# Edge attributes' keys and values computed in the layer-0 gather stage; node and edge passes of a two-layer graph network rewritten around them

## The chip, the cores and the metric

One Trainium2 chip; the kernel runs on one core. The time is device microseconds of an execution, as the median of three runs: 4846.69 before the change (4842.74 to 4849.01).

## The reference

There are 100 000 nodes of 128 numbers, and 50 000 edges (src, dst, 64 attributes each), sorted by dst. All is f32. Layer 0 and layer 1 each end in a layer norm over a residual:

```python
# layer 0
agg = segment_sum(x[src], dst)
h = ((1 + eps) * x + agg) @ W1.T + b1
h = relu(gamma * (h - mean) * rsqrt(var + BN_EPS) + beta)      # mean, var over all nodes
x = layernorm(x + h @ W2.T + b2)
# layer 1, H = 8 heads of C = 16
q = x @ Wq + bq;  k = x @ Wk + bk;  v = x @ Wv + bv;  e = edge_attr @ We
logits = sum(q[dst] * (k[src] + e)) / sqrt(C)                  # per edge and head
alpha = softmax of logits over the edges of one dst
conv = segment_sum(alpha * (v[src] + e), dst) + x @ Wskip + bskip
h = layernorm(conv + x) * g1 + b1n
x = layernorm(x + layernorm(gelu(h @ Wf1 + bf1) @ Wf2 + bf2 + h) * g2 + b2n)
```

## The kernel before, in words

Edges are cut into 98 batches (NB) of 512 (T = 4 tiles of 128 partitions), nodes into 196 groups (NG) of 512. Every engine has a program of its own, written by hand; semaphores join them. `walk` unrolls U = 8 steps into the body of a hardware loop, with the first 16 and the last steps outside it, and `back(j, u, lag)` makes an engine work on the batch or group that lies `lag` steps back. So the order of instructions on each engine is what the code says, and an engine that waits holds up all that is written behind. SP, ScalarE (ACT) and POOL issue the DMAs, in program order too; POOL issues the indexed gathers and scatters, one per 128 rows.

The passes, one after the other:

- **Gather stage** (first half of `layer0_sums`, 37.6 to 556.8 us of the span). Per batch POOL gathers x[src] in four pieces (L332), PE turns the batch's dst (L682, l_spread), DVE compares it with dst to get a 0/1 matrix (L616, l_same), and PE multiplies it with the rows (L699), which sums rows of equal dst. ACT takes the sums out of PSUM and reloads them later; SP zeroes the two big arrays in between, a megabyte at a time (L156), and stores the sums (L490 and L491). Here too the weights are loaded and the tables for later are made.
- **Scatter and Gram pass** (556.8 to 1104 us). POOL writes the sums to their rows; PE accumulates what the batch norm needs.
- **Node pass** (`nodes0`, 1104 to 1845 us). Per group: DVE h = eps1 * x + agg; PE turns h (L1014); ACT copies it out; PE W1 (L1022); ACT relu; PE bias, x by an identity matrix, and W2 into one bank (L1044, L1032, L1035); DVE statistics and the small steps of the norm for two groups at a time; ACT and DVE apply it from PSUM; ACT stores x1. POOL meanwhile gathers the rows of x1 that each batch's dst needs (L1422) and stores them.
- **Edge pass** (`edges1`, 1845 to 3246 us). Per batch POOL gathers x1[src], SP loads the dst rows, the attributes with a column of ones (ea), and others. PE turns rows and attributes (L1381 to L1383), and ACT copies them out. PE makes q with its bias (L1044, L1355), and k and v each as the sum of a product with the rows and one with the attributes (L1358 with L1359, and L1411 with L1412; the biases bk and bv are in the row of ones). DVE multiplies q and k and sums by head (L1302, L1306); PE turns the logits (L1334); DVE takes running maxima over edges of one dst (L1278, L1281); PE turns dst again (L1369, e_wide) and DVE compares it (L1285); PE turns the maximum back (L1371, e_top into e_misc). DVE subtracts, ACT takes exp, DVE weights v (L1295); PE sums over equal dst (L1388) and the weights by themselves (L1389); DVE takes the reciprocal and divides (L1312, L1318), and POOL scatters (L327). The node's own product with Wskip runs alongside, for two groups per step (L1343, L1400). Names: e_misc is a PSUM bank with the turned logits, the turned maximum and the sums of the weights side by side.
- **Joins** (49 us) and the **last node pass** (`nodes1`, 3295 to 4849 us).

The DVE's part of one edge step, which later sections speak of, begins with the batch two steps back and ends with it, and has the batch one step back in between. The wait of PE ahead of the turned logits is

```python
pe.wait_ge(logit_ready, ib + 1)
if not isinstance(ib, int) or ib >= 1:
    pe.wait_ge(den_kept, ib)
pe.transpose(logitT_p, logit[:], ident[:]).then_inc(logitT_ready, 1)
```

## Time and profile before

| | us | note |
|---|---|---|
| median of three runs | 4846.69 | 4842.74 to 4849.01 |
| the profiled execution | 4851.09 | span 4849.3, granted TensorE clock 0.899 |
| PE busy | 4112.8 | 85% of the span |
| POOL busy | 3266.9 | 67% |
| DVE busy | 2625.7 | 54% |
| ACT busy | 2222.6 | 46% |
| DMA | 909.19 MB | 187 GB/s over the span |

Busy shares are means over passes with different limits, so they are to be read by pass. In the page's 40 slices of the span PE stands at 3 to 6 tenths in the first nine slices and at 9 nearly everywhere after them; the DMA engines are the other way round, 8 to 9 tenths first and 4 after.

### The profile page before, as it was taken

The numbers are of one execution on the slowest core, as the hardware profiler recorded it, in microseconds if no ns is written. First come the engines' busy times: TensorE is split into PE (matmuls) and PEld (weight loads), VectorE is DVE, ScalarE is ACT, GpSimd is POOL, SyncE is SP. The second block draws the span as 40 slices with busy tenths as digits, with TensorE's granted clock in tenths as the row PEclk, the third lists the DMA queues.
The fourth block names the chain that finished last, engine by engine and source line by source line (L and its number), as shares of the span: only waits on it lengthen the run. The fifth ranks groups of instructions, "written<-read, shape, count | busy, mean of one in ns | idle before, by whom it ended". The sixth has DMA issues, their size and how long they took to land. (4 is left out here: it accounts for less than half of the span.)

```text
span 4849.3 us, 80047 instructions
## 1 busy us (share of the span) xinstructions
PE 4112.8 (85%) x20730; PEld 2816.9 (58%) x20730; DVE 2625.7 (54%) x7878; ACT 2222.6 (46%) x4605; POOL 3266.9 (67%) x3295
## 2 busy tenths in 40 slices
PE   3545366668999996999999999967999999999997
PEld 2444255555555555888888888853444444444443
DVE  2211132226777761333333333336888898898997
ACT  0111000005666662333333333314888888888887
POOL 5777777773766765655555555536777777777777
PEclk8666577669999997999999999978999999999999
DMA  5988698877898984544444444423344343343442
GB/s 199 345 304 299 241 326 291 280 250 232 292 297 291 299 265 120 149 139 144 142 135 141 142 135 142 137 67 120 133 138 135 134 138 134 134 138 133 135 138 83
DMA packets 510493, 909.19 MB, mean 187 GB/s; under 512 B 134200, under 2 KB 147092, under 8 KB 510264
## 3 DMA queue, kind: packets, MB, share of 16 engines
q1 hardware_dynamic: 392670, 684.71, 42.4%
q0 software_dynamic: 71008, 143.16, 9.8%
q10 hardware_dynamic: 46586, 78.43, 4.7%
q8 instruction: 124, 2.03, 0.2%
q14 instruction: 105, 0.86, 0.1%
HBM read 555.84 MB, written 362.04 MB: 189 GB/s over the span
## 5 line engine op out<-in xcount | busy, mean ns | idle before, releaser
L332 POOL DMA_INDIRECT e_xs<-x,e_idx x392 | 416.7, 1063 | 444.3 <-issue 430.5
L779 POOL TENSOR_TENSOR n_norms_root<-n_norms_spread,half 128x12 f32<-128x12 f32 x205 | 467.9, 2282 | 355.4 <-DVE n_norms_spread L769 355.3
L1643 PE MATMUL n_lin_p<-n_hT,Wf_s 128*128 128x512 f32 x1568 | 704.9, 592 | 1.9 <-ACT n_hT L1665 1.9
L1623 PE MATMUL n_lin_p<-n_act_T,Wf_s 128*128 128x512 f32 x1568 | 703.3, 591 | 3.5 <-DVE n_wT L1699 3.5
L1679 ACT ACTIVATE n_act_T<-n_lin_p,bf_col 128x512 f32<-128x512 f32 (+1 forms) x784 | 537.8, 686 | 288.1 <-PE n_lin_p L1643 286.2
L1422 POOL DMA_INDIRECT n_xd<-x,idx_cols x392 | 425.7, 1086 | 253.5 <-POOLq L847 143.9
L332 POOL DMA_INDIRECT l_rows<-in_x,idx_cols x392 | 398.8, 1017 | 155.3 <-issue 152.9
L327 POOL DMA_INDIRECT agg<-e_att,e_idx x392 | 390.7, 997 | 151.7 <-issue 118.0
L720 PE MATMUL l_G<-l_h 128*128 128x129 f32 x1564 | 312.7, 371 | 204.1 <-DVE l_h L651 202.9
L327 POOL DMA_INDIRECT agg<-l_sums_back,idx_cols x392 | 400.6, 1022 | 119.5 <-issue 112.5
L1643 PEld LDWEIGHTS n_lin_p<-n_hT,Wf_s 128*128 128x128 f32 x1568 | 283.0, 191 | 283.8 <-issue 281.3
L1623 PEld LDWEIGHTS n_lin_p<-n_act_T,Wf_s 128*128 128x128 f32 x1568 | 282.3, 190 | 283.7 <-issue 279.5
L720 PEld LDWEIGHTS l_G<-l_h 128*128 128x128 f32 x1564 | 278.2, 271 | 238.8 <-DVE l_h L651 238.6
L699 PE MATMUL l_total<-l_rows,l_same 128*128 128x128 f32 x784 | 179.4, 402 | 266.6 <-issue 231.7
L961 ACT ACTIVATE n_hT<-n_turned 128x512 f32<-128x512 f32 x196 | 117.5, 599 | 605.3 <-PE n_turned L1014 551.0
L1285 DVE TENSOR_TENSOR e_same<-e_wide,e_dst_f 128x512 f32<-128x512 f32 x98 | 67.8, 692 | 577.4 <-PE e_wide L1369 577.4
L651 DVE SCALAR_TENSOR_TENSOR l_h<-l_x,eps,l_agg 128x512 f32<-128x512 f32 x196 | 147.3, 752 | 367.1 <-DMA l_agg<-agg 353.1
L699 PEld LDWEIGHTS l_total<-l_rows,l_same 128*128 128x128 f32 x784 | 155.9, 296 | 298.8 <-issue 264.9
L793 ACT ACTIVATE n_o<-n_res,n_norms_shift,n_norms_rstd 128x128 f32<-128x128 f32 (+1 forms) x782 | 323.9, 508 | 4.9 <-POOL n_norms_shift L785 4.9
L1772 POOL TENSOR_TENSOR n_wg<-n_wn,g_row 128x512 f32<-128x512 f32 x196 | 320.9, 1637 | 0.0
L616 DVE TENSOR_TENSOR l_same<-l_spread,dst_cols 128x512 f32<-128x512 f32 x98 | 67.8, 692 | 430.4 <-PE l_spread L682 424.6
L793 ACT ACTIVATE n_wn<-n_w_p,n_norms_shift,n_norms_rstd 128x128 f32<-128x128 f32 (+1 forms) x782 | 293.3, 461 | 6.3 <-POOL n_norms_shift L785 6.2
(244 smaller groups left out, 9409.9 us busy)
## 6 DMA issues: line engine op xcount, KB each, us to landing
n_agg<-agg SPq DMA_DIRECT2D x390, 256.0 KB, 3.5
agg<-zeros SPq DMA_DIRECT2D x50, 1000.0 KB, 5.4
x<-zeros SPq DMA_DIRECT2D x50, 1000.0 KB, 4.9
l_x<-in_x SPq DMA_DIRECT2D x195, 256.0 KB, 4.2
l_agg<-agg SPq DMA_DIRECT2D x195, 256.0 KB, 4.3
n_x<-in_x SPq DMA_DIRECT2D x195, 256.0 KB
x<-n_o ACTq DMA_DIRECT2D x195, 256.0 KB
e_x_rows<-x SPq DMA_DIRECT2D x195, 256.0 KB
```

Of the source, the lines that this page charges most:

```text
L327: return pool.indirect_dma_start(dram, bass.IndirectOffsetOnAxis(index, 0), rows, None, bounds_check=last_row, oob_is_err=False)
L332: return pool.indirect_dma_start(rows, None, dram, bass.IndirectOffsetOnAxis(index, 0), bounds_check=last_row)
L651: dve.scalar_tensor_tensor(out=h[0:p, s, 0:t, 0:D], in0=xs[0:p, u, 0:t], scalar=eps1[0:p], in1=ags[0:p, u, 0:t], op0=ALU.mult, op1=ALU.add ...
L699: mm = pe.matmul(cols(total[:, b % 2])[:, t, :], same[:, b % 2, t, :], rows[:, b % S, t, :], start=True, stop=True)
L720: mm = pe.matmul(G[:, 0:D + 1], h[0:p, u % S, c, 0:D], h[0:p, u % S, c, :], start=first, stop=last)
L779: pool.tensor_tensor(n.root[:, u], n.spread[:, u], by_kind(half), ALU.pow).then_inc(n.root_ready, 1)
L793: last = act.activation(to[0:p, c, :], y[0:p, c, :], ACT.Identity, bias=n.shift[0:p, ub, kind, c:c + 1], scale=n.rstd[0:p, ub, kind, c:c + 1])
L1422: return pool.indirect_dma_start(rows, None, dram, bass.IndirectOffsetOnAxis(index, 0), bounds_check=last_row, oob_is_err=False)
L1623: mm = pe.matmul(lin2_p[:, 0:t * p], Wf2_s[:, f, :], act_T[:, ub % 2, f, 0:t * p], start=(f == 0), stop=(f == F - 1))
L1643: pe.matmul(lin1_p[:, f, 0:t * p], Wf1_s[:, f * D:(f + 1) * D], hT[:, ub % S, 0:t * p], start=True, stop=True).then_inc(lin1_ready, 1)
L1679: act.activation(act_T[:, ub % 2, f, 0:t * p], lin1_p[:, f, 0:t * p], ACT.Gelu, bias=bf1_col[:, f:f + 1]).then_inc(gelu_ready, 1)
L1772: pool.tensor_tensor(wg[0:p, ub % 2, 0:t], wn[0:p, ub % 2, 0:t], g2_row[0:p, 0:t], ALU.mult).then_inc(wg_ready, 1)
```

## The change

1. In the gather stage each batch's attributes are loaded (SP), turned and multiplied with We for keys and values together (PE, 256 columns, with bk and bv); ACT and DVE copy one half each out of PSUM, and SP stores 512 KB to `kv_edge`. dst is stored as f32 rows (`dst_rows`). The buffers of the sums go from 12 and 16 to 8 and 12.
2. In the node pass x is no longer added by PE; DVE adds it into a buffer in SBUF (L990 of the changed kernel), from which statistics and norm are taken. The norm's small steps take four groups at a time, and the lags between engines are set anew.
3. In the edge pass the attributes are neither loaded nor turned; 512 KB of `kv_edge` are loaded per batch and added to k and v by DVE (L1407, L1391). q's bias is added by DVE as well (L1403) in place of ACT's copy. dst comes as a broadcast load, and PE doesn't turn it. The weights stand behind the values as 8 more columns, so that one product sums both (136 columns, three tiles in one bank and the fourth in e_misc), and reciprocal, copy and division come in two pieces.

The diff, cut to its core:

```diff
-SUMS = 12
-BACK = 16
+SUMS = 8
+BACK = 12
...
+                    if i < NB - 1:
+                        sp.dma_start(ea[:, i % S, :, 0:DE],
+                                     edge_attr[i * B:(i + 1) * B].rearrange("(t p) d -> p t d", p=P))\
+                          .then_inc(ea_in[i % S], 16)
...
+                def store_kv(i):
+                    sp.wait_ge(k_ready, i + 1)
+                    sp.wait_ge(v_ready, i + 1)
+                    sp.dma_start(kv_edge[i], kv[:, i % 2]).then_inc(kv_out[i % 2], 16)
...
+                    for b in ((0, 1, 2) if i == 0 else (i + 2,)):
+                        if b < NB:
+                            load_ea(b)
+                    if i >= 2:
+                        store_kv(i - 2)
                     for n in range(2 * NZ * i // NB, 2 * NZ * (i + 1) // NB):
                         zero_part(sp, n)
...
+                    if i == 1:
+                        sp.dma_start(dst_rows, dst_f[:].rearrange("b t e -> b (t e)")).then_inc(s_dst, 16)
...
+                    act.wait_ge(kv_p_ready, i + 1)
+                    if i >= 2:
+                        act.wait_ge(kv_out[i % 2], i // 2 * 16)
+                    act.activation(kv[:, i % 2, 0:2].rearrange("p t k d -> p (t k d)"), kv_p[:, 0], ACT.Copy)\
+                       .then_inc(k_ready, 1)
...
+                def kv_high(i):
+                    dve.wait_ge(kv_p_ready, i + 1)
+                    if i >= 2:
+                        dve.wait_ge(kv_out[i % 2], i // 2 * 16)
+                    dve.tensor_copy(kv[:, i % 2, 2:4].rearrange("p t k d -> p (t k d)"), kv_p[:, 1])\
+                       .then_inc(v_ready, 1)
...
+                    if i >= 2:
+                        kv_high(i - 2)
+                    dve.wait_ge(eaT_p_ready, i + 1)
+                    if i >= 2:
+                        dve.wait_ge(kv_p_ready, i - 1)
+                    dve.tensor_copy(eaT[:, i % 2].rearrange("p t e -> p (t e)"), eaT_p).then_inc(eaT_ready, 1)
...
+                        pe.wait_ge(ea_in[i % S], (i // S + split) * 16)
+                        if i >= 1:
+                            pe.wait_ge(eaT_ready, i)
+                        for t in range(T):
+                            mm = pe.transpose(eaT_p[:, t * P:(t + 1) * P], ea[:, i % S, t], ident[:])
+                        mm.then_inc(eaT_p_ready, 1)
...
+                        for t in range(T):
+                            mm = pe.matmul(kv_p[:, t // 2, t % 2 * 2 * D:(t % 2 + 1) * 2 * D], eaT[:, b % 2, t],
+                                           We_s[:].rearrange("e k d -> e (k d)"), start=True, stop=True)
+                        mm.then_inc(kv_p_ready, 1)
...
-    assert NG % 2 == 0
+    Q = 4
...
+                        dve.wait_ge(lin2_ready, gb + 1)
+                        if late(jb):
+                            dve.wait_ge(o_ready, gb - U + 1)
+                        dve.tensor_tensor(y[0:p, ub, 0:t], rows(lin2[:, ub % 2], p, t), xs[0:p, ub, 0:t], ALU.add)\
+                           .then_inc(y_ready, 1)
...
+                    jb, ub, g = back(j, u, 2)
+                    if works(g, NG):
+                        p, t = geometry(g)
+                        pe.wait_ge(hT_ready, g + 1)
+                        if not isinstance(g, int) or g >= 2:
+                            pe.wait_ge(rT_ready, g - 1)
+                        pe.matmul(lin1[:, ub % 2, 0:t * p], W1T[:], hT[:, ub % S, 0:t * p],
+                                  start=True, stop=True).then_inc(lin1_ready, 1)
...
-                        if not isinstance(g, int) or g >= S:
-                            pe.wait_ge(o_ready, g - S + 1)
-                            pe.wait_ge(o_last_ready, g - S + 1)
-                        add_bias(pe, y_p[0:p, ub % S, 0:t * D], onesB, b2_3, p, t)
-                        pe.matmul(y_p[0:p, ub % S, 0:t * D], ident[0:p, 0:p],
-                                  xs[0:p, ub, 0:t].rearrange("p t d -> p (t d)"), start=False, stop=False)
+                            pe.wait_ge(y_ready, g - 1)
+                        add_bias(pe, lin2[0:p, ub % 2, 0:t * D], onesB, b2_3, p, t)
                         for c in range(t):
-                            mm = pe.matmul(y_p[0:p, ub % S, c * D:(c + 1) * D],
+                            mm = pe.matmul(lin2[0:p, ub % 2, c * D:(c + 1) * D],
                                            rT[:, ub % S, c * p:(c + 1) * p], W2T[:], start=False, stop=(c == t - 1))
-                        mm.then_inc(y_ready, 1)
...
-        ex = sb("e1_ex", [P, TH])
-        exv = sb("e1_exv", [P, T, D])
+        exv = sb("e1_exv", [P, T, D + H])
+        ex = exv[:, :, D:D + H]
+        dst_b = sb("e1_dst_b", [P, S, T, P])
...
-                            sp.dma_start(ea[:, s, :, 0:DE],
-                                         edge_attr[bass.ds(i * B, B)].rearrange("(t p) d -> p t d", p=P))\
-                              .then_inc(ea_in[s], 16)
...
+                        sp.dma_start(kv[:, s], kv_edge[bass.ds(ib, 1)].rearrange("b p t k d -> (b p) t k d"))\
+                          .then_inc(kv_in[s], 16)
...
+                        sp.dma_start(dst_b[:, s].rearrange("p t e -> p (t e)"),
+                                     dst_rows[bass.ds(ib, 1)].to_broadcast([P, T * P])).then_inc(dst_b_in[s], 16)
...
-                        act.wait_ge(kq_ready, ib + 1)
-                        if not isinstance(ib, int) or ib >= 1:
-                            act.wait_ge(qk_ready, ib)
-                        act.activation(q[:], q_p[:], ACT.Copy).then_inc(q_ready, 1)
...
-                        dve.wait_ge(spread_ready, ib + 1)
+                        dve.wait_ge(dst_b_in[s], (r + 1) * 16)
                         dve.wait_ge(dstf_ready, ib + 1)
-                        dve.tensor_tensor(same[:], wide[:], dst_f[:, ub].unsqueeze(2).to_broadcast([P, T, P]),
+                        if not isinstance(ib, int) or ib >= 1:
+                            dve.wait_ge(sums_ready, ib)
+                        dve.tensor_tensor(same[:], dst_b[:, s], dst_f[:, ub].unsqueeze(2).to_broadcast([P, T, P]),
                                           ALU.is_equal).then_inc(same_ready, 1)
...
+                        dve.wait_ge(v_ready, ib + 1)
+                        dve.wait_ge(kv_in[s], (r + 1) * 16)
+                        dve.tensor_tensor(vv[:].rearrange("p (t d) -> p t d", d=D),
+                                          v_p[:].rearrange("p (t d) -> p t d", d=D), kv[:, s, :, 1, :], ALU.add)\
+                           .then_inc(vv_ready, 1)
...
-                        dve.tensor_tensor(exv[:].rearrange("p t (h c) -> p (t h) c", c=C),
-                                          v_p[:].rearrange("p (n c) -> p n c", c=C),
-                                          ex[:].unsqueeze(2).to_broadcast([P, TH, C]), ALU.mult)\
+                        dve.tensor_tensor(exv[:, :, 0:D].rearrange("p t (h c) -> p t h c", c=C),
+                                          vv[:].rearrange("p (t h c) -> p t h c", h=H, c=C),
+                                          ex.unsqueeze(3).to_broadcast([P, T, H, C]), ALU.mult)\
                            .then_inc(exv_ready, 1)
...
+                           .then_inc(q_ready, 1)
+                        r, s = turn_of(jb, ub)
+                        dve.wait_ge(kv_in[s], (r + 1) * 16)
+                        dve.tensor_tensor(kk[:].rearrange("p (t d) -> p t d", d=D),
+                                          k_p[:].rearrange("p (t d) -> p t d", d=D), kv[:, s, :, 0, :], ALU.add)\
+                           .then_inc(kk_ready, 1)
                         dve.wait_ge(q_ready, ib + 1)
-                        dve.tensor_tensor(qk[:], k_p[:], q[:], ALU.mult).then_inc(qk_ready, 1)
+                        dve.wait_ge(kk_ready, ib + 1)
                         dve.wait_ge(qk_ready, ib + 1)
                         if not isinstance(ib, int) or ib >= 1:
                             dve.wait_ge(diff_ready, ib)
...
+                        rd = rden[:].rearrange("p (t h) -> p t h", h=H)
+                        dve.reciprocal(rd[:, 0:T - 1], sums_p[0][:, :, D:W])
+                        dve.reciprocal(rd[:, T - 1:T], sums_p[1][:, :, D:W]).then_inc(rden_ready, 1)
...
-                           .then_inc(att_ready, 1)
+                        for half, t0, t1 in ((1, T - 1, T), (0, 0, T - 1)):
+                            last = dve.tensor_tensor(att[:, s, t0:t1].rearrange("p t (h c) -> p t h c", c=C),
+                                                     sums_p[half][:, :, 0:D].rearrange("p t (h c) -> p t h c", c=C),
+                                                     rd[:, t0:t1].unsqueeze(3).to_broadcast([P, t1 - t0, H, C]),
+                                                     ALU.mult)
+                        last.then_inc(att_ready, 1)
 
                 walk(dve, NB, AHEAD + 2, body)
...
-                            pe.wait_ge(den_kept, ib)
+                            pe.wait_ge(att_ready, ib)
                         pe.transpose(logitT_p, logit[:], ident[:]).then_inc(logitT_ready, 1)
...
                             pe.wait_ge(qk_ready, ib)
-                        add_bias(pe, q_p[:], onesB, bq_3, P, T)
                         for t in range(T):
-                            pe.matmul(q_p[:, t * D:(t + 1) * D], xdT[:, ub % 2, t], Wq_s[:], start=False,
-                                      stop=(t == T - 1))
+                            pe.matmul(q_p[:, t * D:(t + 1) * D], xdT[:, ub % 2, t], Wq_s[:], start=True, stop=True)
                         for t in range(T):
-                            pe.matmul(k_p[:, t * D:(t + 1) * D], xsT[:, ub % 2, t], Wk_s[:], start=True, stop=False)
-                            mm = pe.matmul(k_p[:, t * D:(t + 1) * D], eaT[:, ub % 2, t], We_s[:, 0, :],
-                                           start=False, stop=True)
+                            mm = pe.matmul(k_p[:, t * D:(t + 1) * D], xsT[:, ub % 2, t], Wk_s[:], start=True,
+                                           stop=True)
                         mm.then_inc(kq_ready, 1)
...
-                        pe.wait_ge(dstf_ready, ib + 1)
-                        if not isinstance(ib, int) or ib >= 1:
-                            pe.wait_ge(att_ready, ib)
-                        for t in range(T):
-                            mm = pe.transpose(wide[:, t, :], dst_f[:, ub, t:t + 1].to_broadcast([P, P]), ident[:])
-                        mm.then_inc(spread_ready, 1)
                         pe.transpose(top_p, top[:], ident[0:TH, 0:TH]).then_inc(topT_ready, 1)
...
                         pe.wait_ge(exv_ready, ib + 1)
+                        pe.wait_ge(top_kept, ib + 1)
                         for t in range(T):
-                            pe.matmul(wide[:, t, :], same[:, t, :], exv[:, t, :], start=True, stop=True)
-                            mm = pe.matmul(den_p[:, t * H:(t + 1) * H], same[:, t, :], ex[:, t * H:(t + 1) * H],
-                                           start=True, stop=True)
+                            mm = pe.matmul(sum_of(t), same[:, t, :], exv[:, t, :], start=True, stop=True)
...
```

The gather stage, a batch in the middle. SP before (agg and l_sums are the big array and the sums; rows_side and sums_out are their stores):

```order
L156 DMA agg<-zeros 128x2000
L490 DMA rows_side<-l_sums 4x1x128 x2
L491 DMA sums_out<-l_sums 128x512
L156 DMA agg<-zeros 128x2000
L490 DMA rows_side<-l_sums 4x1x128 x2
L491 DMA sums_out<-l_sums 128x512
```

and SP in the change:

```order
L480 DMA l_ea<-in_edge_attr 128x4x64
L496 DMA kv_edge<-l_kv 128x1024
L158 DMA agg<-zeros 128x2000
L515 DMA breaks<-brk 392x1x129
L534 DMA rows_side<-l_sums 4x1x128 x2
L535 DMA sums_out<-l_sums 128x512
```

The load of attributes (two batches ahead) and the store of keys and values (two batches back) stand ahead of the zeros and of the batch's own sums; the store of breaks is one that eight of the batches have in both kernels.

The edge pass, one step of DVE before, from the running maximum to the division:

```order
L1278 SCALAR_TENSOR_TENSOR e_run<-e_brk,e_misc 32x128
L1281 SCALAR_TENSOR_TENSOR e_top<-e_brk,e_run 32x128
L1285 TENSOR_TENSOR e_same<-e_wide,e_dst_f 128x512
L1288 TENSOR_TENSOR e_diff<-e_logit,e_misc 128x32
L1291 COPY e_soft<-e_misc 128x4x8
L1295 TENSOR_TENSOR e_exv<-e_v_p,e_ex 128x512
L1302 TENSOR_TENSOR e_qk<-e_k_p,e_q 128x512
L1306 TENSOR_REDUCE e_logit<-e_qk 128x32
L1312 RECIPROCAL e_rden<-e_misc 128x32
L1315 COPY e_soft<-e_misc 128x4x8
L1318 TENSOR_TENSOR e_att<-e_wide,e_rden 128x512
```

and in the change, from the turned maximum on (the maxima and the comparison stand ahead as before):

```order
L1384 TENSOR_TENSOR e_diff<-e_logit,e_misc 128x32
L1387 COPY e_soft<-e_misc 128x4x8
L1391 TENSOR_TENSOR e_vv<-e_v_p,e_kv 128x512
L1396 TENSOR_TENSOR e_exv<-e_vv,e_exv 128x4x128
L1403 TENSOR_TENSOR e_q<-e_q_p,bq_row 128x512
L1407 TENSOR_TENSOR e_kk<-e_k_p,e_kv 128x512
L1412 TENSOR_TENSOR e_qk<-e_kk,e_q 128x512
L1416 TENSOR_REDUCE e_logit<-e_qk 128x32
L1423 RECIPROCAL e_rden<-e_wide 128x24
L1424 RECIPROCAL e_rden<-e_misc 128x8
...
L1431 TENSOR_TENSOR e_att<-e_wide,e_rden 128x384
```

Three operations of 512 columns (L1391, L1403, L1407) have come between the turned maximum and the reduction.

PE in the same step before, from the bias of q to the turned maximum:

```order
L1044 MATMUL e_q_p<-bq,onesB 128x512
L1355 MATMUL e_q_p<-Wq_s,e_xdT 128x128 x4
L1358 MATMUL e_k_p<-Wk_s,e_xsT 128x128
L1359 MATMUL e_k_p<-We_s,e_eaT 128x128
...
L1369 MATMUL e_wide<-ident,e_dst_f 128x128 x4
L1371 MATMUL e_misc<-ident,e_top 128x32
```

and in the change:

```order
L1468 MATMUL e_q_p<-Wq_s,e_xdT 128x128 x4
L1470 MATMUL e_k_p<-Wk_s,e_xsT 128x128 x4
L1477 MATMUL e_misc<-ident,e_top 128x32
```

The bias, the four products of attributes (each follows one of rows) and the four turns of dst are gone from between q and the turned maximum.

## Rows read from the trace of the kernel before

**Rows 1.** Busy time by stretches of the span: gather stage, node pass, edge pass.
```profile
core 0: us, PE busy (x) PEld busy (x) DVE busy (x) ACT busy (x) POOL busy (x), PEclk, DMA share, GB/s
37.60:556.80 519.20, 253.62 (x1173) 220.21 (x1173) 81.39 (x133) 59.20 (x98) 398.79 (x392) 0.66 0.85 307
...
1104.00:1845.00 741.00, 699.78 (x3326) 412.37 (x3326) 508.85 (x2057) 472.63 (x1077) 483.08 (x490) 0.97 0.85 277
1845.00:3246.00 1401.00, 1310.19 (x9892) 1144.05 (x9892) 482.98 (x1275) 447.43 (x883) 807.36 (x784) 0.95 0.46 136
```

**Rows 2.** Groups of instructions on POOL: busy, mean ns, then idle before and releasers.
```profile
L332 POOL DMA_INDIRECT l_rows<-in_x,idx_cols x392 | 398.8, 1017 | 155.3 <-issue 152.9 <-PE l_total L699 2.1 <-DMA x<-zeros 0.3
L332 POOL DMA_INDIRECT e_xs<-x,e_idx x392 | 416.7, 1063 | 444.3 <-issue 430.5 <-DVE e_idx L337 13.8
```

**Rows 3.** Timeline of the node pass: start, duration, instruction, idle before.
```profile
1502.35 1.13 PE L1032 MATMUL n_y<-n_x,ident 128*128 128x512 f32 x2
1503.31 1.05 PE L1035 MATMUL n_y<-W2T,n_rT 128*128 128x128 f32 x8
...
1505.91 1.13 PE L1032 MATMUL n_y<-n_x,ident 128*128 128x512 f32 x2
...
1798.37 1.05 POOL L1422 DMA_INDIRECT n_xd<-x,idx_cols  x1 [1.29 <-POOLq L847]
1799.73 1.00 POOL L1422 DMA_INDIRECT n_xd<-x,idx_cols  x1 [0.30 <-issue]
...
1804.54 1.05 POOL L1422 DMA_INDIRECT n_xd<-x,idx_cols  x1 [0.59 <-issue]
```

**Rows 4.** Timeline of the edge pass, one step on PE and DVE.
```profile
2502.20 0.27 PE L1334 MATMUL e_misc<-ident,e_logit 128*32 128x128 f32 x1
...
2505.22 0.39 PE L1044 MATMUL e_q_p<-bq,onesB 3*128 3x512 bf16 x1
...
2505.54 1.16 PE L1355 MATMUL e_q_p<-Wq_s,e_xdT 128*128 128x128 f32 x8
...
2508.85 0.24 PE L1371 MATMUL e_misc<-ident,e_top 32*128 32x32 f32 x1
...
2510.04 0.69 DVE L1295 TENSOR_TENSOR e_exv<-e_v_p,e_ex 128x512 f32<-128x512 f32 x1 [0.19 <-ACT e_ex L1240]
2510.65 0.68 DVE L1302 TENSOR_TENSOR e_qk<-e_k_p,e_q 128x512 f32<-128x512 f32 x1
...
2511.36 0.69 DVE L1306 TENSOR_REDUCE e_logit<-e_qk 128x32 f32<-128x512 f32 x1
...
2512.77 0.36 DVE L1312 RECIPROCAL e_rden<-e_misc 128x32 f32<-128x32 f32 x1 [0.72 <-PE e_misc L1389]
...
2513.17 0.69 DVE L1318 TENSOR_TENSOR e_att<-e_wide,e_rden 128x512 f32<-128x512 f32 x1
...
2515.28 0.27 PE L1334 MATMUL e_misc<-ident,e_logit 128*32 128x128 f32 x1
```

**Rows 5.** Waits in 1900 to 3200 us: waiter, releaser, us, count, longest.
```profile
PE e_misc L1334 <- issue: 29.7, 9, 3.8
```

**Rows 6.** DMA queues, 2000 to 3000 us: packets, MB, share of 16 engines.
```profile
q1 hardware_dynamic: 95429, 105.06, 36.1%
...
q8 instruction: 78, 1.28, 0.6%
```

**Rows 7.** Busy time by stretches: a step after the loop's turn; a stretch with pauses.
```profile
2146.96:2160.04 13.08, 10.46 (x54) 8.37 (x55) 1.46 (x4) 1.68 (x3) 6.79 (x7) 0.74 0.49 150
1879.20:1882.60 3.40, 2.05 (x19) 2.06 (x20) 0.61 (x3) 2.22 (x5) 1.79 (x2) 1.00 0.68 159
```

**Rows 8.** Busy time by stretches: two batches of the gather stage.
```profile
145.60:156.16 10.56, 5.18 (x25) 3.58 (x24) 8.36 (x18) 1.19 (x2) 8.43 (x8) 0.53 1.03 386
```

**Rows 9.** DMA queues in 37.6 to 556 us.
```profile
q1 hardware_dynamic: 34066, 127.97, 62.4%
```

More of the change, by code:

```diff
@@ L799, in nodes0 @@
            bn_scale, bn_shift, onesB, b2_3):
-    assert NG % 2 == 0
+    Q = 4
+    assert NG % Q == 0 and U % Q == 0
     with ExitStack() as part:
@@ L997, in body @@
                         act.dma_start(group(x1, g), o[0:p, ub % S, 0:t]).then_inc(x1_out[ub % S], 16)
-                walk(act, NG, 9, body)
+                    jb, ub, g = back(j, u, 7)
+                    if ub % Q == 0 and works(g, NG):
+                        v = slice(ub, ub + Q)
+                        act.wait_ge(spread_ready, jb * (U // Q) + ub // Q + 1)
+                        act.activation(deviation[:, v], spread[:, v], ACT.Sqrt, scale=1.0 / D)\
+                           .then_inc(deviation_ready, 1)
+                walk(act, NG, 10, body)
                 for g in range(NG - S, NG):
```

369 lines of the change are left out of this document (200 added, 169 removed).

## The prediction, made before the changed kernel ran

> **What bounds the kernel now.** I read the busy time by stretches first [rows 1], with the stretches cut where the five passes over the data begin and end, and then one step of each stage that the diff touches. The layer-0 gather (first stretch, 519.20 us) is not bound by TensorE or DVE (253.62 and 81.39 us busy): POOL's gathers fill 398.79 us, 392 of them at 1017 ns, with 152.9 us of gaps that wait for nothing shown [rows 2]. That is 519.2/392 = 1.32 us each, 5.3 per batch of 512 edges: POOL paces it, and DMA is close behind, at 0.85 of its time and 307 GB/s [rows 1]. The node pass (second stretch, 741 us) has PE busy for 699.78, and the edge pass (third, 1401 us) for 1310.19. So a gain is to be had on PE there, and extra transfers will be felt in the first stretch. The scatter and the last node pass are not changed, and I take them as they are.
>
> **The node pass, per group of 512 nodes (196 groups).** One group is 1505.91 − 1502.35 = 3.56 us of PE [rows 3]. The identity multiply that adds x takes 1503.31 − 1502.35 = 0.96 of it. Without it PE needs 2.60. DVE is busy 508.85/196 = 2.60 us per group [rows 1]; it gains one add of 512 columns (0.68, as the multiply of that size in [rows 4]), and halving the number of its short norm steps (four groups at a time) saves an estimated 0.4, so it stands at 2.9. Two other things are then slower than PE. POOL's four gathers and one store per batch, where they wait for nothing, run from 1798.37 to 1804.54, 6.17 us per batch or 3.09 per group [rows 3]. And the DMA engines are at 0.85 of 741 us, which is 630 us or 3.21 per group [rows 1]. I take 3.2: −0.36 × 196 = **−71 us**. The ends are −93 (POOL's 3.09, transfers overlapping better) and −41 (3.35, DVE's chain with a wait in each group).
>
> **The edge pass, per batch of 512 edges (98 steps).** A step is 2515.28 − 2502.20 = 13.08 us, PE-bound [rows 4]. PE loses the bias of q (2505.54 − 2505.22 = 0.32). Between 2505.54 and 2508.85 stand 28 matrix passes, 3.31 us: 8 of q, 16 of the keys and 4 that turn dst; the 8 of the keys' edge part and the 4 of dst go. Behind them the edge part of the values goes too, and the turning of the attributes and the separate sums of the weights. With about 4 us of work gone, PE no longer sets the step; a ring through PE and DVE does. In it PE turns the logits and has to pass the skip product and q and k before it turns the running maximum: 3.02 us (2502.20 to 2505.22), and 16 of 28 passes of 3.31, which is 1.89, together 4.91. From there DVE has everything: 1.19 us from the turned maximum to the product exv (2508.85 to 2510.04), less the wait of 0.19 for ScalarE and plus the new add for the values (0.61, the distance from exv to qk), 1.61; then exv 0.61, the new add of q's bias 0.61 (a copy on ScalarE before), the new add for the keys 0.71 (the next product waits for it, as the reduction does for qk, 2510.65 to 2511.36), qk 0.71, the reduction 0.61, reciprocal and copies, now in two pieces, 0.65 (0.40 now, 2512.77 to 2513.17, and 0.25 estimated for the second pieces), and the division of the sums, also in two, 0.8. That is 4.70, and 6.3 with the 1.61. Only then may PE turn the next logits, since its wait is now for the divided sums and no longer for the copy ahead of them. 4.91 + 6.3 = 11.2 us per step, and 98 × (13.08 − 11.2) = 184. POOL needs eight times 1.03 + 0.30 us [rows 2, 3], 10.6 per step, and is just covered. Ahead of these steps, at the turn of the loop, PE stands still nine times for 29.7 us in all [rows 5] while instructions are fetched (1.28 MB on their own queue in 1000 us [rows 6]), and it runs at a granted clock of 0.74 in the step that follows [rows 7]. PE's slack takes in an estimated 12 us of that. Sum: **−196 us**. The ends: −255 (POOL's 10.6 per step, 243, and the same 12) and −106 (a step of 12.0).
>
> SP's queue there loses the load of the attributes and gains two: 512 KB of keys and values, 256 KB of broadcast indices. At 0.46 DMA share [rows 1] I cost them at nothing; they are issued ahead with four buffers, and what hides them is more than a step of time. If that cover is gone, the add for the values is late by what a load takes.
>
> **The gather stage.** New per batch: a load of 128 KB in pieces of 256 bytes, a store of 512 KB, eight turns and products on PE, two copies on DVE and one on ScalarE. PE (253.62 of 519.20), DVE and ScalarE have room [rows 1]. In SP's queue the load goes two batches ahead and the store stands two batches behind, so that neither holds the sums' stores of its own batch. What counts are bytes: 519.2 us × 307 GB/s = 159.4 MB now [rows 1], + 98 × 0.524 = 51.4 for keys and values, + 12.8 for the attributes, − 1.0 for what is gone, = 222.6 MB. For a rate I have 307/0.85 = 361 GB/s if the share is filled, and 386 in the best window of two batches [rows 8]: 617 and 577 us. I take the lower rate, nearest to a whole stage, and 615 us: **+96**. By prices per queue the load and store alone would be 51.4 MB at 128 MB in 0.624 × 518 us, 396 GB/s [rows 9], +130, and the attributes from +44 (by bytes, at 105.06 MB in 0.361 × 1000 us [rows 6]) to +190 (per packet: 95429 in the same 361 us, and 50 000 pieces). As part of both fits in the 15% that is free, the ends are +58 and +200; no gain is possible, as POOL's 1.32 us per gather stay. The Trainium skill, "DMA: Bandwidth & Descriptors", gives some 358 GB/s as a core's share of memory ("Specifications") and 425 for a 16 MB load on a core alone ("Measured"): this sum would be 622 us by the one and 524 by the other, and the 386 of the window lies between them.
>
> The profiled execution took 4851.09 us with a span of 4849.3, 4.4 over the median of 4846.69. 4851 + 96 − 71 − 196 = 4680, against the median **4676 us**.
>
> **Rivals.** (a) The transfers of the gather stage find room: the window with 386 GB/s [rows 8] speaks for it, the 307 over the whole stage against. The stage then costs 0 to +20 instead of +96: 4590. (b) The edge step is longer than its ring: each of the three new DVE operations is one more wait on another engine, and the two pieces cost more than estimated. At 12.1 us per step 0.9 × 98 = 88 comes back: 4764. (c) Slower than before: PE, which now stands still in the middle of every step, drops to the lower clock level (1.2 GHz). Its 4.91 us in the ring become 9.8, the step 16, and 98 × 4.9 = 480 us are lost if it is so in every step: up to 5156. It decides from 171/480, that is where the clock is down in more than 36% of the steps. For it speaks the clock of 0.74 after a stop at the loop's turn [rows 7], and 0.66 in the gather stage where PE works half the time [rows 1]; against it the 3.40 us in which PE was busy 2.05 and the clock was still 1.00 [rows 7]. In the Trainium skill, "TensorE: Matmul & The Clock Gate" ("A second HAM failure mode: psum-queue depth-cycling") tells of a kernel whose clock went up and down as PE stopped for a moment between groups; if it held here it would be this case. (d) The 256-byte pieces cost by the packet: +200 instead of +96, 4780. For it speaks the price per packet in [rows 6], against it that the edge pass carries the same pieces today at a share of 0.46.
>
> **How the numbers follow.** Forecast 0.50, (a) 0.12, (b) 0.20, (c) 0.05, (d) 0.13. The range goes from 4570, where (a) meets the better end of the node pass, to 4780, where (b) and (d) end; left out are (c), (b) and (d) together, and parts of the ends. Some 0.2%, 10 us, is what a measurement of this kernel can tell from no change. Every case but (c), and (b) with (d) and the worse ends (0.01), is faster by more than that: 0.93 faster, 0.01 within it, 0.06 slower.
>
> **What would show it.** Gather stage near 615 us with DMA share above 0.95, and POOL's gathers waiting; near 520 it is (a), near 720 (d). Node pass at 3.2 us per group with POOL or DMA filled and PE under 85%. Edge step at 11.2 with DVE going without a gap from the turned maximum to the division, and PE waiting at the logits' turn for DVE; a granted clock under 0.9 there is (c). It is wrong if one of the three stages moves to the other side, or if the adds wait for the loads of keys and values.

## The result and the profile after

The changed kernel takes 4529.29 us (median of four runs, 4525.69 to 4533.57), 0.9348 of the kernel before, with a 95% interval of 0.9332 to 0.9365. That is 315 us less, where 171 less were forecast, and it lies outside the range of 4570 to 4780. The profiled execution took 4529.43 us with a span of 4527.7.

To compare the two traces stage by stage I cut both at the same events: the first gather of POOL, its first scatter, its last small operation behind the Gram pass, the first gather of the edge pass, the first product of the joins, the first turned rows of the last node pass. The times between these marks, in us, with what the prediction had:

| stage | before | after | moved by | forecast |
|---|---|---|---|---|
| gather | 518.3 | 578.7 | +60.4 | +96 |
| scatter and Gram | 540.6 | 559.0 | +18.4 | 0 |
| node pass | 751.3 | 654.0 | −97.3 | −71 |
| edge pass | 1415.7 | 1110.6 | −305.1 | −196 |
| joins | 40.5 | 40.8 | +0.3 | 0 |
| last node pass | 1544.4 | 1545.7 | +1.3 | 0 |

Busy time by stretches of the kernel after, gather, scatter, node and edge pass in this order (columns as in [rows 1]):

```profile
38.86:617.55 578.69, 468.27 (x2276) 402.85 (x2275) 197.99 (x317) 106.80 (x188) 397.35 (x392) 0.79 1.01 372
617.55:1176.51 558.96, 346.73 (x1668) 304.86 (x1666) 158.98 (x214) 5.05 (x9) 413.90 (x399) 0.67 0.83 280
1176.51:1830.55 654.04, 545.72 (x2934) 354.09 (x2934) 540.42 (x1824) 487.04 (x1028) 468.48 (x492) 0.93 0.90 314
1830.55:2941.18 1110.63, 906.53 (x6680) 779.51 (x6680) 693.30 (x1866) 343.23 (x688) 809.93 (x784) 0.96 0.71 228
```

The gather stage is now filled by transfers (share 1.01, 372 GB/s, against 0.85 and 307 in [rows 1]). As I read the waits, they start at the store of keys and values, whose two buffers the copies need again, and reach POOL's gathers through PE (waits in 40 to 570 us: total, times, longest):

```profile
ACT l_kv L615 <- DMA kv_edge<-l_kv: 374.6, 81, 7.5
POOL l_rows L334 <- PE l_total L776: 67.2, 28, 5.6
```

More than two such buffers were not tried. In the node and edge passes PE is no longer the bound: 545.72 of 654 and 906.53 of 1110.6 us.

One step of the edge pass after, on PE and DVE, answers to [rows 4] (timeline: start, duration, instruction, idle time before and its releaser):

```profile
2415.70 0.28 PE L1448 MATMUL e_misc<-ident,e_logit 128*32 128x128 f32 x1 [0.82 <-DVE e_att L1431]
...
2420.52 0.24 PE L1477 MATMUL e_misc<-ident,e_top 32*128 32x32 f32 x1
2420.80 0.19 DVE L1384 TENSOR_TENSOR e_diff<-e_logit,e_misc 128x32 f32<-128x32 f32 x1 [3.23 <-PE e_misc L1477]
...
2421.02 0.69 DVE L1391 TENSOR_TENSOR e_vv<-e_v_p,e_kv 128x512 f32<-128x512 f32 x1
2421.74 0.69 DVE L1396 TENSOR_TENSOR e_exv<-e_vv,e_exv 128x512 f32<-128x512 f32 x1
2422.35 0.68 DVE L1403 TENSOR_TENSOR e_q<-e_q_p,bq_row 128x512 f32<-128x512 f32 x1
...
2422.95 0.68 DVE L1407 TENSOR_TENSOR e_kk<-e_k_p,e_kv 128x512 f32<-128x512 f32 x1
...
2423.74 0.69 DVE L1412 TENSOR_TENSOR e_qk<-e_kk,e_q 128x512 f32<-128x512 f32 x1
2424.46 0.69 DVE L1416 TENSOR_REDUCE e_logit<-e_qk 128x32 f32<-128x512 f32 x1
2425.07 0.30 DVE L1423 RECIPROCAL e_rden<-e_wide 128x24 f32<-128x24 f32 x1
...
2425.67 0.55 DVE L1431 TENSOR_TENSOR e_att<-e_wide,e_rden 128x384 f32<-128x384 f32 x1
2426.36 0.27 PE L1448 MATMUL e_misc<-ident,e_logit 128*32 128x128 f32 x1 [0.91 <-DVE e_att L1431]
```

The reader is to see the ring: DVE waits 3.23 us for the turned maximum, then runs without a gap to the division, and PE waits 0.91 for that division before it turns the next logits. From maximum to logits it is 2426.36 − 2420.52 = 5.84 us. In nearly all steps the turned logits are 10.62 us apart (13.08 before). Two views of the same pass, 1900 to 2850 us, are the waits of PE (total, times, longest) and the groups on POOL:

```profile
PE e_misc L1448 <- DVE e_att L1431: 80.3, 89, 0.9
PE e_wide L1492 <- DVE e_exv L1396: 60.6, 88, 0.9
```

```profile
L334 POOL DMA_INDIRECT e_xs<-x,e_idx x353 | 370.0, 1048 | 111.4 <-issue 111.4
L329 POOL DMA_INDIRECT agg<-e_att,e_idx x355 | 361.6, 1019 | 108.2 <-issue 108.2
```

POOL has 708 transfers in 950 us with 0.31 us between two on average: 370.0 + 361.6 + 111.4 + 108.2 = 951. It is full too. The loop's turns no longer show any stop on PE. The waits of [rows 5] have no counterpart.

### The profile page after: what moved, and what is told of

Same layout as the page of the kernel before. It is cut to its first block and busy times, and to the rows that moved or that the text cites. A ratio compares the mean times of both kernels' runs of the same rounds, so it can differ in the third digit from the quotient of the medians.

```text
span 4527.7 us, 77158 instructions
## 1 busy us (share of the span) xinstructions
PE 3793.4 (84%) x18280; PEld 2595.5 (57%) x18280; DVE 2980.1 (66%) x8417; ACT 2183.7 (48%) x4458; POOL 3259.4 (72%) x3295
## 5 line engine op out<-in xcount | busy, mean ns | idle before, releaser
L1523 POOL DMA_INDIRECT n_xd<-x,idx_cols x392 | 410.5, 1047 | 171.4 <-issue 114.8
L329 POOL DMA_INDIRECT agg<-l_sums_back,idx_cols x392 | 407.3, 1039 | 119.5 <-issue 111.3
L819 PE MATMUL l_G<-l_h 128*128 128x129 f32 x1564 | 323.2, 379 | 186.4 <-DVE l_h L726 185.7
L796 PE MATMUL l_kv_p<-We_s,l_eaT 65*128 65x256 f32 x784 | 246.1, 469 | 81.9 <-DVE l_kv L671 78.8
L1839 DVE TENSOR_TENSOR n_z<-n_zs,n_norms_shift 128x512 f32<-128x512 f32 x196 | 294.8, 1504 | 0.5
L615 ACT ACTIVATE l_kv<-l_kv_p 128x512 f32<-128x512 f32 x98 | 58.5, 597 | 444.0 <-DMA kv_edge<-l_kv 433.0
L854 DVE BATCH_NORM_STATS2 n_norms_stat<-n_w_p 128x6 f32<-128x128 f32 (+1 forms) x782 | 174.3, 286 | 148.0 <-PE n_w_p L1734 148.0
```

Of the source, the lines that this page charges most:

```text
L329: return pool.indirect_dma_start(dram, bass.IndirectOffsetOnAxis(index, 0), rows, None, bounds_check=last_row, oob_is_err=False)
L796: mm = pe.matmul(kv_p[:, t // 2, t % 2 * 2 * D:(t % 2 + 1) * 2 * D], eaT[:, b % 2, t], We_s[:].rearrange("e k d -> e (k d)"), start=True, ...
L819: mm = pe.matmul(G[:, 0:D + 1], h[0:p, u % S, c, 0:D], h[0:p, u % S, c, :], start=first, stop=last)
L1523: return pool.indirect_dma_start(rows, None, dram, bass.IndirectOffsetOnAxis(index, 0), bounds_check=last_row, oob_is_err=False)
L1839: dve.tensor_tensor(z[0:pa, s, 0:ta], zs[0:pa, ua % 2, 0:ta], norms.shift[0:pa, ua, 0, 0:ta].unsqueeze(2).to_broadcast([pa, ta, D]), ALU.a ...
```

## The experiments

A time with a ratio is the median of four executions, one without is a single execution; stages are cut at the marks of the table.

**Where the edge pass's time went: the turn of the loop.** The node pass of the change was put into the kernel before (the function `nodes0` replaced whole).

> The kernel before with the node pass of the change and nothing else. The stage took 762.1 us before and 654.05 in the change (from the end of the Gram pass to the first gather of the edge pass). If the parts add up, this kernel saves the same 108 us: 4737. If part of that gain hangs on the new gather stage or on the place of buffers, it saves less, 71 as predicted or under: 4775 or more.

Measured: 4693.23 us, ratio 0.9676 (0.966 to 0.9693). The node pass took 656.1 us, so −95.2 and as good as in the whole change. (By the table's marks it took 751.3 before; the 762.1 of the expectation, and so its 108, had been cut elsewhere.) But the edge pass, not edited, took 1344.9 in place of 1415.7: 70.8 us went with it, and its steps are all 13.08 to 13.17 long. So the stops at the turn of the loop had gone, although the loop was the same. Five kernels asked why.

```diff
-    with eng.Fori(2, full) as j:
+    with nc.Fori(2, full, engines=[eng.engine], hint_back_edge=True) as j:
```

> The kernel before, with a hint to PE's loop of the edge pass that its closing branch is taken. Theory: the nine turns of that loop cost some 8 us each (steps of 16.4 and 17.7 us in place of 13.08, twice nine of them) because PE's instructions are fetched there; then the long steps go, and 9 x 8 = 73 us with them: 4772. Rival: the stop at the turn is something else (a load that is late, a register), and nothing changes: 4845.

Measured: 4793.48, edge pass 1346.2, no long step.

```diff
-    with eng.Fori(2, full) as j:
-        for u in range(U):
+    with eng.Fori(4, full) as j:
+        for u in range(S):
```

> The kernel before, with PE's loop of the edge pass unrolled by 4 steps and not 8, so twice as many turns of a body of half the size. It turns and compares the first batch's dst in place of each batch's own. Theory, size of the body: with half the instructions the body stays where it was fetched, and the long steps go, 4772. Rival, a price per turn: twice as many turns, twice 73 us, 4918.

Measured: 4786.69, edge pass 1344.9, no long step, though there are twice as many turns. A turn has no price of its own.

```diff
-    with eng.Fori(2, full) as j:
-        for u in range(U):
-            body(j, u)
+    with eng.Fori(2, full, 2) as j:
+        for u in range(U):
+            body(j, u)
+        for u in range(U):
+            body(j + 1, u)
```

> The change, with PE's loop of the edge pass unrolled by 16 steps and not 8. Theory, size of the body: the change's body of 8 steps is short enough to stay and one of 16 is not; the five turns then show long steps again, 5 x 8 us or less, as PE has 1.6 us of waits per step: 4529 to 4569, with steps well over 12.25 in the trace and megabytes on the instruction queue. Rival, slack: the turn costs nothing since PE waits in each step anyway, and all steps stay at 10.62: 4529.

Measured: 4573.9, edge pass 1153.3, +42.7. Four pairs of long steps (14.5 to 15.5, then 12.9 to 14.0), 28 us, have come, where the change has none; the rest are single steps of 12.25, 16 in place of 8. The stops are those of [rows 5] again (waits of PE, 1900 to 2950 us):

```profile
PE e_misc L1463 <- issue: 20.8, 4, 5.8
```

So slack on PE does not hide them, and a longer body brings them back. That leaves the loop of before, the same body with and without the stops. Its place in the program was tried by increments of a semaphore on PE ahead of the edge pass.

```diff
+                for _n in range(100):
+                    pe.sem_inc(shift_steps, 1)
```

> The kernel before, with 100 semaphore increments on PE ahead of its program of the edge pass, which only move the loop to another place in the program. Theory, place: the nine long turns of before come from where the loop lies, since the new node pass alone removed them without an edit to the edge pass (1415.7 to 1344.9 us from its first gather to the joins); then they go here too: some 4778, edge pass 1345. Rival: the node pass itself or what it leaves (queues, times of arrival) removed them, and a shift does nothing: 4848, edge pass 1416, or a few us more.

Measured: 4853.61, edge pass 1413.1. The stops stayed, but with other lengths: 14.8 to 15.3 and 17.0 to 19.7 us, in place of 16.2 to 17.0 and 16.2 to 17.8. That spoke against the theory as I had put it, but not against a place for the loop that 100 does not reach, and a second shift was tried.

```diff
-                for _n in range(100):
+                for _n in range(160):
```

> The kernel before, with 160 increments on PE ahead of its program of the edge pass in place of 100. Theory, place: the body of that loop counts 1707 instructions as the program has them, begins at instruction 6744 in before (long steps), 6844 with 100 increments (long steps, of other lengths) and 6631 with the new node pass (none). If what counts is the place of the body, modulo some size, there is a place between that is as good as 6631, and 6904 is my guess for one: edge pass 1345, total 4778. Rival, something else than the place took the long steps away in the kernel with the new node pass: edge pass 1416 and total 4848 again, with long steps of some length.

Measured: 4803.13, and no long step. The turned logits at one turn of the loop, first of before, then with 100, then with 160 increments (timeline):

```profile
2132.55 0.27 PE L1334 MATMUL e_misc<-ident,e_logit 128*32 128x128 f32 x1
2149.58 0.28 PE L1334 MATMUL e_misc<-ident,e_logit 128*32 128x128 f32 x1 [3.79 <-issue]
2165.81 0.27 PE L1334 MATMUL e_misc<-ident,e_logit 128*32 128x128 f32 x1
```

```profile
2139.66 0.27 PE L1338 MATMUL e_misc<-ident,e_logit 128*32 128x128 f32 x1
2154.69 0.28 PE L1338 MATMUL e_misc<-ident,e_logit 128*32 128x128 f32 x1 [1.79 <-issue]
2173.22 0.27 PE L1338 MATMUL e_misc<-ident,e_logit 128*32 128x128 f32 x1
```

```profile
2140.07 0.27 PE L1338 MATMUL e_misc<-ident,e_logit 128*32 128x128 f32 x1
2153.15 0.27 PE L1338 MATMUL e_misc<-ident,e_logit 128*32 128x128 f32 x1
2166.23 0.27 PE L1338 MATMUL e_misc<-ident,e_logit 128*32 128x128 f32 x1
```

The instruction queue in 2000 to 3000 us moves 78 packets and 1.28 MB in before [rows 6]. In three of the other kernels, with 100 increments, with the body of 16 steps, and with 160 increments, it is:

```profile
q8 instruction: 79, 1.29, 0.5%
```

```profile
q8 instruction: 55, 0.90, 0.3%
```

```profile
q8 instruction: 10, 0.16, 0.1%
```

The four other kernels without long steps (new node pass, hint, 4 steps, and the change) have 3, 9, 6 and 7 packets there. The traffic comes with the stops and goes with them, so I take the stops for fetches of PE's instructions. That the place in the program decides is shown for the body of before: with 0 and 100 increments it stops, with 160 not. The increments also delay PE's first turned rows (they come 14.5 and 23.7 us after the pass's first gather, 10.8 before), but with the new node pass they come after 10.0 and the stops are gone, so it is not the delay that removes them. The body's length was tried at one place for each length, so what it does by itself is not shown apart from the place. With the loop elsewhere the edge pass of before would have taken 1345 us. (With 160 increments it took 1358.9, since the first turned rows then come later.)

**What holds the step of 10.62 us: the ring or POOL.** The add of q's bias was put where DVE waits for the turned maximum, one scatter of four was left out, and both together.

```diff
+                    add_q(j, u)
                     jb, ub, ib = back(j, u, 2)
                     if works(ib, NB):
                         r, s = turn_of(jb, ub)
                         dve.wait_ge(topT_ready, ib + 1)
```

> The change, with the add of q's bias on DVE put ahead of the wait for the turned maximum, where DVE stands idle for 3.2 us per step. Theory, ring: the step of 10.62 us is the ring through PE and DVE; it loses the add's 0.6 us, 98 x 0.6 = 59, 4470. Rival, POOL: eight indexed transfers of 1.02 to 1.05 us with 0.30 between them are 10.6 us too, and the step stays: 4525 to 4529.

```diff
-                        for t in range(T):
+                        for t in range(3):
                             scatter_rows(pool, agg
```

> The change, with three of four scatters per batch in the edge pass (the fourth tile's rows are not scattered). Ring: the step stays at 10.62, 4529. POOL: it loses up to 1.3 us per step until the ring's own length shows, which the trace gives as 4.82 + 5.72 = 10.54; so 4520 to 4529 by either, and the gaps on POOL tell: 0.30 everywhere if POOL paced the step, over 1 us per step in front of a scatter if the ring does.

> The change, with both: the add of q's bias early and three of four scatters per batch. If ring and POOL stand at the same length and either alone holds the step, this one falls to 10.0 us per step, 59 us: 4470, where each edit alone does nothing. If the ring alone held it, it is as the early add alone. If neither, 4529.

Measured: 4528.22 (ratio 0.9354, 0.9333 to 0.9375) with the add early; 4535.46 with fewer scatters; 4449.07 with both, the edge pass 1109.3, 1117.2 and 1035.3 us. With fewer scatters the steps are still 10.62, while POOL now stands idle, ahead of the gathers (waits of POOL, 1900 to 2850 us; 111.4 in the change): the ring alone.

```profile
POOL e_xs L334 <- issue: 207.9, 347, 3.3
```

With the add early most are 10.02, but every few steps one of 11 to 16 us stands between, in which PE waits for gathered rows (waits of PE, 1900 to 2850 us):

```profile
PE e_xsT_p L1497 <- DMA e_xs<-x,e_idx: 62.6, 36, 4.2
```

With both, the steps are 9.93 to 10.07 throughout the loop. So the ring sets 10.62, and POOL stands directly behind it at the same mean: eight transfers with their gaps are 8 × 951/708 = 10.75 us in the change, and its mean step, with the few long ones, is 10.75 too. Either edit alone is worth nothing, and both 75 us of the edge pass, where 59 were expected (the steps of 12.25 went as well). The third one leaves rows out and is no version to keep.

**The edge part alone.** The attributes went back into the edge pass, with everything else of the change kept (in the edge pass ea, eaT and the products with We as before, no kv_edge; in the gather stage nothing of them).

```diff
-                        dve.tensor_tensor(kk[:].rearrange("p (t d) -> p t d", d=D),
...
+                            mm = pe.matmul(k_p[:, t * D:(t + 1) * D], eaT[:, ub % 2, t], We_s[:, 0, :],
+                                           start=False, stop=True)
```

> The change without its edge part: attributes are loaded and turned in the edge pass and multiplied by PE into keys and values there, as before, and the gather stage has none of it; the rest of the change stays (node pass, q's bias on DVE, broadcast dst, sums with the weights in one product). Gather stage and the pass behind it return to 518 and 541 to 548 us, -70 to -79. In the edge pass PE has 9.03 us of work per step in the change and gets some 2.2 more, 11.3, while DVE's ring loses the adds for values and keys, 1.3. Theory: PE paces the step at 11.3 to 11.8, +67 to +115, and the edge part alone is worth -40 to +10: 4519 to 4570. Rival: PE's clock or its waits make the step 12.5 or more, +184, and the edge part is worth 100: 4640.

Measured: 4562.02, ratio 0.9406 (0.939 to 0.9421). The gather stage took 517.9, the scatter 548.2, the edge pass 1213.7 with steps of 11.77 to 11.95. PE has 1106.37 us of that stretch:

```profile
1761.95:2975.70 1213.75, 1106.37 (x8639) 978.90 (x8639) 561.69 (x1670) 389.88 (x786) 864.46 (x784) 0.98 0.59 177
```

So moving the edge part costs 71.6 us (578.7 + 559.0 − 517.9 − 548.2) and gives back 103.1 (1213.7 − 1110.6). Of the 315 us it is worth 33. The edge pass's 305.1 then fall into 70.8 for the stops at the turn, 131.2 for the other edits of this pass (1344.9 − 1213.7: dst loaded, q's bias on DVE, one product for both sums) and 103.1 for the edge part.

**The node pass and the gather stage.**

```diff
-                        for t in range(T):
+                        for t in range(T - 1):
                             gather_dst(pool, xd[:, b % U, t, :], x1, idx_cols[:, b, 1, t:t + 1].bitcast(U32), last_row)\
```

> The change, with three of four gathers of x1 rows per batch in the node pass (the fourth tile of the dst rows stays zero). Theory: POOL, at 5.87 to 6.03 us per batch without a gap, sets the end of the node pass, 59 us after PE's last turned group; with 4.6 per batch it follows the groups, and 40 to 50 us go: 4480 to 4490. Rival: the pass is set by DVE, the DMA engines or the groups' own pace (2.92 us per group), and POOL only follows: 4520 to 4529.

Measured: 4503.95, node pass 623.5, −30.5, less than the 40 to 50. POOL does set the end: from PE's last turned group to the edge pass it is 43.8 us in place of 73.1. It does not set the pace of the groups, which stays at 2.92 us (2.91); what does was not tried.

```diff
-                            load_ea(b)
...
-                        pe.wait_ge(ea_in[i % S], (i // S + split) * 16)
```

> The change, without the load of the edge attributes in the gather stage (all attributes are ones; everything else is as it was). Theory, bytes: 12.8 MB at the stage's 372 GB/s are 34 us, and the stage falls from 578.7 to 545: 4495. Rival, packets: the 256-byte pieces cost more than their bytes, and the stage falls to POOL's own 519: 4470. If the load was hidden, nothing: 4529.

Measured: 4479.84; the gather stage 538.8 and the scatter 548.1, −40 and −11. The 12.8 MB are worth 51 us, more than by bytes (34) and far from the 190 by packets.

```diff
-                    for n in range(2 * NZ * i // NB, 2 * NZ * (i + 1) // NB):
+                    for n in range(EARLY * i // NB, EARLY * (i + 1) // NB):
...
+                        zero_part(act, n)
```

> The change, with 30 of the 50 megabytes of zeros for x1 written by ScalarE's queue during the scatter and Gram pass in place of SyncE's in the gather stage. Theory, the gather stage is bound by bytes (DMA share 1.01, 372 GB/s): 31 MB less are 83 us, cut off by POOL's 519, so -60; the pass behind takes them at a share of 0.83 and pays +0 to +30: 4470 to 4500. Rival, the second pass has no room either: its 156 MB become 187 at 280 GB/s, +110, and the sum is +50: 4580.

Measured with EARLY = 70 of 100 parts: 4484.06, ratio 0.9247 (0.9232 to 0.9263). The gather stage took 539.5, so −39 where −60 was expected, the scatter 551.1.

> The change, with all 50 parts of the zeros for x1 written from ScalarE's queue during the scatter and Gram pass. With 30 of them moved the gather stage took 539.5 us and the pass behind it 551.1 in place of 578.7 and 559.0. Theory: 20 MB less bring the gather stage down to POOL's own pace, 520, and the pass behind pays less than 15 for them: 4465 to 4485. Rival: the second pass fills up, at 207 MB of 370 GB/s 559 us and more: 4490 to 4510.

Measured with EARLY = 50, no part of x1's zeros in the gather stage: 4476.6, ratio 0.9235 (0.9218 to 0.9251), the fastest complete version here. Its two stretches:

```profile
38.34:571.90 533.56, 432.48 (x2355) 374.80 (x2353) 204.37 (x327) 114.16 (x197) 396.78 (x393) 0.88 0.93 327
571.90:1120.26 548.36, 318.54 (x1587) 289.42 (x1587) 152.43 (x204) 0.00 (x0) 413.66 (x400) 0.68 0.96 360
```

The second pass moved 197 MB (548.36 us at 360 GB/s) in place of 156 and was shorter than in the change, without the wait of 12.0 us for the rows of the batches' ends. In the gather stage POOL's gathers now run at their own pace, as the theory had it, and end at 559.0, 520.7 us after their start. The rest of the 533.6 is one wait, ahead of the first scatter (timeline):

```profile
563.80 0.46 SPq L158 DMA_DIRECT2D agg<-zeros  x1
571.90 1.02 POOL L329 DMA_INDIRECT agg<-l_sums_back,idx_cols  x1 [12.89 <-issue]
```

The program makes the first scatter wait for the last of agg's zeros. With EARLY = 50 these are spread over the whole stage and the last is issued at 563.80; in the change it was issued at 350. Zeros of agg written earlier were not tried.

## Why the prediction was wrong, step by step

The time lies 147 us under the forecast, and the sum of the stages of the two profiled executions 151. By the table 109 of these are the edge pass, 26 the node pass and 17 the gather stage with the scatter, less 2 for the rest. The edge and node passes lie beyond even their better ends, −255 and −93, and the range stopped short of those: +58 −93 −255 would have put its lower bound at 4557 and not 4570.

**The edge pass (−305.1, forecast −196).** This is the step that failed, in two of its terms. First, "PE's slack takes in an estimated 12 us" of the turns of the loop: it was 71 us, and not by slack. The nine turns cost 8 us each in long steps, against 3.3 in the wait of [rows 5] alone; the low clock of the following step and the second long step belong to the price and stood in the steps' distances. In the change the loop's body is shorter (6680 products on PE in the pass, 9892 before [rows 1]) and lies elsewhere; which of the two took the stops away there is not shown, but in the kernel before a change of place was enough. A wait whose releaser is "issue" and that comes with traffic on the instruction queue should have been a case of its own: it stays, or it goes whole.

Second, the ring: the mechanism was right in each link (the waits on exv and on the division, DVE without a gap), but its size was 10.62 and not 11.2, 98 × 0.58 = 57 us. The two terms, 71 − 12 = 59 and 57, less 13 for eight steps of 12.25, make 103 of the 109. PE's part was forecast as 4.91 and is 2420.52 − 2415.70 = 4.82. DVE's part was forecast as 6.3 and is 5.84. The 1.19 us from maximum to exv in [rows 4] held a wait that was not the ring's: DVE was still at the comparison of dst, which came late because PE turned dst just ahead (timeline of before):

```profile
2508.96 0.69 DVE L1285 TENSOR_TENSOR e_same<-e_wide,e_dst_f 128x512 f32<-128x512 f32 x1 [5.59 <-PE e_wide L1369]
2509.57 0.18 DVE L1288 TENSOR_TENSOR e_diff<-e_logit,e_misc 128x32 f32<-128x32 f32 x1
```

With dst loaded, exv starts 1.22 us after the maximum, the new add included, where 1.61 were forecast. The rest is small: from the first reciprocal to the next logits, with copies and both pieces of the division, it is 2426.36 − 2425.07 = 1.29, where 0.65 + 0.8 were taken. POOL's 10.6 was forecast as "just covered"; with 10.75 it was not covered, but level with the mean step.

**The node pass (−97.3, forecast −71).** The step that failed is the 3.2 us per group: both floors behind it, POOL's 3.09 and the DMA engines' 3.21, were too high. The 6.17 us per batch of POOL [rows 3] held a gap of 0.59 where 0.30 is the rule. After the change (timeline) a batch takes 1809.88 − 1804.02 = 5.86, 2.93 per group, and PE's groups come 2.92 apart:

```profile
1804.02 1.05 POOL L1523 DMA_INDIRECT n_xd<-x,idx_cols  x1 [0.30 <-issue]
...
1809.88 1.05 POOL L1523 DMA_INDIRECT n_xd<-x,idx_cols  x1 [0.30 <-issue]
```

And the DMA share was read as a price per byte (0.85 × 741 us, 3.21 per group): 277 GB/s were a share of 0.85 [rows 1], and now 314 are one of 0.90. So in these rows a share tells that the engines have something in hand, not how much room is left. From the first to the last turned group the pass lost 118 us (687.7 to 569.6); 21 of that came back behind the last group, where the edge pass now waits for POOL (73.1 us, 52.4 before).

**The gather stage (+78.8 with the scatter, forecast +96).** The mechanism was right: transfers became the bound. The rate was 372 GB/s, near the best window of before (386) and not 361; the stage ended at 578.7, where 577 was the lower of the two figures, and part of the stores ran on into the scatter, which was forecast to stay and lost 18.4: POOL waited 12.0 us there for the rows of the batches' ends, whose load stands in SP's queue behind all stores of the gather stage. The other 6 to 7 us are no effect of the change: its 392 scatters took 1039 ns in place of 1022, but in six other kernels whose gather stage has none of the edge part they took 1034 to 1052, and the pass 547 to 552 us. So the edge part's price here is nearer to the 71.6 measured by taking it back. The Trainium skill's two figures ("DMA: Bandwidth & Descriptors", "Specifications" and "Measured") of 358 and 425 GB/s enclose the measured 372.

**The rivals.** (a) did not hold, as the gather stage lost 60; (b) and (d) did not either, and the adds did not wait for the loads of keys and values, since DVE goes without a gap. (c) left a trace. In eight of the 97 steps the granted clock was lower, and for some 3.3 us PE's products came 0.21 us apart in place of 0.11:

```profile
2232.11:2242.63 10.52, 9.02 (x68) 7.72 (x69) 6.89 (x21) 3.48 (x7) 8.08 (x9) 1.00 0.71 233
2253.28:2265.53 12.25, 10.65 (x68) 9.39 (x69) 7.00 (x20) 3.49 (x7) 9.51 (x10) 0.86 0.81 261
```

That is a common step and a long one (granted clock 1.00 and 0.86), 1.6 us more each, some 13 us in all and not 480. PE's two pauses per step did not hold the clock down (0.96 over the pass). A clock that goes up and down as PE stops for a moment, the Trainium skill's case ("TensorE: Matmul & The Clock Gate", "A second HAM failure mode: psum-queue depth-cycling"), would be these few steps at most; that the pauses set them off is not shown.

## What to carry to other kernels

Before costing an edit to an unrolled loop, look for long steps at its turns, with waits on nothing shown and traffic on the instruction queue. They can vanish or come by a change of code elsewhere, and a comparison of two kernels then holds an amount that no edit explains; here a hint at the loop, a shorter body and another place each removed them. When a ring through two engines is costed from a trace, take each link from its releaser to its start, and leave out waits whose cause the change removes. Where two bounds come within some per cent of each other, one edit alone shows nothing: move both.

## What had not been expected of the hardware

The same loop, with the same instructions, runs with or without 71 us of stops by where it lies in the program: with 0 and 100 increments ahead of it they are there, with 160 not. A hint on the closing branch removes them as well (edge pass 1346.2), without any other edit. And the clock's falls by single steps come with steps of 10.62 us and not with the steps of 10.02 in the kernel with both edits; what sets them off stays open.
